# Layers 0 and 2 in plain fp32 instead of split fp32r, and the modulation computed with its weights stationary

**Trace summary.** The page is one execution under the profiler, slowest core; times in us unless marked ns, Lnnn a source line. Parts: engine busy times, 40 slices in busy tenths (PEclk is TensorE's granted clock), DMA queues, the critical chain, the costliest instruction groups (busy, mean ns, idle before and its releaser), DMA issues.

```text
span 317.4 us, 8327 instructions; the slowest of 8 cores (305.2 to 317.4 us)
## 1 busy us (share of the span) xinstructions
PE 296.8 (94%) x3352; PEld 254.3 (80%) x3352; DVE 194.1 (61%) x769; ACT 151.6 (48%) x340; POOL 58.5 (18%) x72
## 2 busy tenths in 40 slices
PE   3699999999999999999999999989899899999994
PEld 3259578877688789999888788978787788999994
DVE  6345266859889988779587837435915846135511
ACT  4215356455423853530256553945386256453730
POOL 4202079304320013000041003030202200021000
PEclk9757799999999999999999999999999955899999
DMA  5894356200120000030390000000000000000000
GB/s 84 185 251 130 102 142 182 62 3 2 42 77 2 2 2 3 3 106 2 100 307 7 2 2 1 2 2 3 0 2 3 0 2 3 0 2 0 21 0 19
DMA packets 10310, 14.76 MB, mean 47 GB/s; under 512 B 2520, under 2 KB 6576, under 8 KB 10144
## 3 DMA queue, kind: packets, MB, share of 16 engines
q1 hardware_dynamic: 10272, 14.24, 16.7%
HBM read 13.93 MB, written 0.31 MB: 45 GB/s over the span
## 4 chain that ended last, share of the span: by engine, by line
PE 55%; issue 18%; DVE 17%; ACT 2%; DMA 2%; POOL 2%; SPq 1%; POOLq 0%; DVEq 0%
PE p_S L1833 11%; PE p_B L1819 8%; PE p_B L1970 6%; DVE s_MX L1495 5%; PE p_B L1825 4%; DMA s_Pm<-in_mod 2%; PE p_B L2085 2%; PE p_B L1925 2%; DVE s_pC L1740 2%; PE p_B L1841 2%; PE p_S L1916 2%; PE p_B L1843 2%; DVE s_pC L1733 1%; PE p_B L1900 1%; ACT s_H L1245 1%
## 5 line engine op out<-in xcount | busy, mean ns | idle before, releaser
L1833 PE MATMUL p_S<-s_eye 128*128 128x128 bf16 x1011 | 71.6, 229 | 3.0 <-DMA s_eye<-in_eye 2.6
L1833 PEld LDWEIGHTS p_S<-s_eye 128*128 128x128 bf16 x1011 | 63.9, 103 | 8.7 <-DMA s_eye<-in_eye 2.8
L1495 DVE TENSOR_REDUCE s_MX<-p_S 128x4 f32<-128x512 f32 x48 | 31.0, 684 | 3.0 <-PE p_S L1888 2.9
L1970 PE MATMUL p_B<-s_pC,s_H 128*128 128x144 f32 (+1 forms) x240 | 31.8, 288 | 0.2 <-ACT s_H L1245 0.2
L1245 ACT ACTIVATE s_H<-p_B,s_pC 128x256 f32<-128x256 f32 (+1 forms) x48 | 21.9, 475 | 20.8 <-PE p_B L1819 20.5
L1970 PEld LDWEIGHTS p_B<-s_pC,s_H 128*128 128x128 f32 (+1 forms) x240 | 30.1, 190 | 0.7 <-ACT s_H L1245 0.5
L1191 ACT ACTIVATE s_Pm<-p_S 128x1024 f32<-128x1024 f32 x24 | 24.2, 1024 | 10.9 <-PE p_S L1916 10.6
L1061 POOL TENSOR_TENSOR s_s<-s_s,s_half 128x32 f32<-128x32 f32 x4 | 21.7, 5435 | 30.0 <-DVE s_s L1463 30.0
L1065 POOL TENSOR_TENSOR s_X<-s_X,s_GA 128x144 f32<-128x144 f32 x12 | 6.0, 498 | 97.4 <-DVE s_GA L1524 97.4
L1833 PE MATMUL p_B<-s_eye 128*128 128x128 bf16 x287 | 20.7, 222 | 0.5 <-DVE s_OC L1515 0.4
L1740 DVE SCALAR_TENSOR_TENSOR s_pC<-s_pC 128x240 f32<-128x240 f32 (+14 forms) x60 | 19.2, 320 | 2.1
(11 more groups left out here) (314 smaller groups left out, 630.8 us busy)
## 6 DMA issues: line engine op xcount, KB each, us to landing
s_pC<-in_rotw SPq DMA_DIRECT2D x8, 256.0 KB, 2.6
s_SG<-in_main SPq DMA_DIRECT2D x6, 288.5 KB, 4.2
s_GATE<-gates SPq DMA_DIRECT2D x3, 576.0 KB, 4.4
s_pC<-in_pack SPq DMA_DIRECT2D x1, 1450.0 KB, 7.1
s_SGS<-in_mains SPq DMA_DIRECT2D x6, 180.3 KB, 5.2
s_pC<-in_mod SPq DMA_DIRECT2D x2, 432.0 KB, 5.0
s_pC<-in_pack SPq DMA_DIRECT2D x2, 362.5 KB, 7.6
s_pC<-in_rott SPq DMA_DIRECT2D x8, 64.0 KB, 2.6
```

Of the source, the lines that this page charges most:

```text
L1495: e.tensor_reduce(MX[n % 2][:, 4 * q:4 * q + 4], bank["s1", (n, q // 2)][:, 512 * (q % 2):512 * (q % 2) + 512].rearrange("p (h k) -> p h k ...
L1833: e.matmul(bk[:, 0:128], warm, warm, start=True, stop=True)
L1970: ins = e.matmul(bk[:, 256 * i2:256 * i2 + C], hb[0:n, c, 128 * t:128 * t + 128], w2[l][0:n, 5 * x + c, :], start=(c == 0), stop=(c == 4))
```

**Timings so far.**

- time, median of 3 runs: 315.38 us (315.18 to 315.94)
- profiled execution, its own time and its span: 319.19 us, 317.4 us
- spans of the eight cores: 305.2, 311.8, 314.9, 314.0, 305.4, 317.4, 311.8, 314.0 us
- mean granted TensorE clock of the same: 0.981, 0.954, 0.955, 0.955, 0.981, 0.939, 0.954, 0.949
- busy, slowest core: TensorE, VectorE, ScalarE, GpSimd: 296.8, 194.1, 151.6, 58.5 us
- of TensorE, the `hum` matmuls (line 1833): 71.6 us into one PSUM tile, 20.7 us into the others (1298 matmuls)
- VectorE, low parts of the activations (lines 1451, 1453, 1557, 1559): 2.5 us each, 6 each
- VectorE, low parts of the weights (lines 1418, 1419): 577 columns: 12 in 9.0 us; 432: 4 in 2.4 us; 144: 6 in 1.8 us; 63: 4 in 0.8 us
- ScalarE, high parts of the activations (lines 1133, 1135, 1221, 1223): 2.4, 2.4, 2.4, 2.5 us, 6 each
- ScalarE, high parts of the weights (lines 1117, 1118): 577 columns: 12 in 8.0 us; 432: 4 in 2.2 us; 144: 6 in 1.8 us; 63: 4 in 1.0 us
- span in 40 slices, granted clock: `9757799999999999999999999999999955899999`

**Computes.**

```python
# x: 32 x 128 x 144, cond: 32 x 144; three transformer layers (0, 2, 3) around a rotation (1)
# layer 0 and layer 2
mod = silu(cond) @ w_mod + b_mod                  # six blocks of 144: shift, scale, gate, twice
xn  = ln(x) * (1 + sc_msa) + sh_msa
q, k, v = split(xn @ w_qkv + b_qkv)               # 16 heads of 9; layer 0 also normalises q and k per head
x = x + g_msa * (softmax(q k^T / 3) v @ w_proj + b_proj)
xn2 = ln(x) * (1 + sc_mlp) + sh_mlp
x = x + g_mlp * (gelu(xn2 @ w1 + b1) @ w2 + b2)   # 144 -> 576 -> 144
# layer 1: x + (x U)(R - 1) U^T, U from the QR of P (144 x 64), R = expm of a skew 64 x 64 matrix per sample
# layer 3: as layer 2, but a mixture of 4 experts, of which the two with the largest gate logits count
```

**Patch.** Layers 0 and 2 keep their weights and activations in fp32 as they are and take two fp32 matmuls per product; layer 3 stays split. The modulation's weights become the stationary operand, in blocks of 128 and 80 columns with the padding and the added one already in them, so that shift and scale come out with channels on partitions; only the gates are still computed in rows. The small first loads are one packed tile, the layer 0 modulation weights come in halves (attention first), and x in two parts. The planner's DMA model and its constants, those for the `hum` matmuls among them, are new, and so is the place of most steps.

```diff
 SGC = 577
 LAY = (0, 2, 3)
+PLAIN = (0, 2)
 NE = {0: 1, 2: 1, 3: 4}
 FCOLS = {l: NE[l] * FF + (4 if l == 3 else 64) for l in LAY}
+NPU, NPM = len(PLAIN) * B // 2, len(PLAIN) * B // G
 NA = len(LAY) * B
...
 
 
 PIECES = []
-for l_, part_, width_ in ((0, "q", 432), (0, "f", FCOLS[0]), (2, "q", 432), (2, "f", FCOLS[2]), (3, "q", 432),
-                          (3, "f", FCOLS[3])):
-    step_ = 144 if (l_, part_) == (0, "q") else SGC
-    PIECES += [(l_, part_, c, min(step_, width_ - c)) for c in range(0, width_, step_)]
+for l_, part_, width_ in ((3, "q", 432), (3, "f", FCOLS[3])):
+    PIECES += [(l_, part_, c, min(SGC, width_ - c)) for c in range(0, width_, SGC)]
 
 
...
@@ -250,12 +250,12 @@
 
 ISSUE = {"md": (600, 1700), "od": (640, 1800), "oc": (670, 1800), "oa": (435, 1700), "ob": (565, 1200), "ga": (490, 2000)}
 
-RATE, EACH = 250, 500
+RATE, EACH, RINGS = 280, 400, 4
 
 
 
 CHAIN = "na", "nb", "lx", "ly", "lz", "lu"
-RESERVED = {"dve": 495}
+RESERVED = {"dve": 11}
 
...
@@ -263,8 +263,8 @@
 
 
 
-HUM = 55, -227
-WARM, MORE, FORCE = 1.0, 1.104, 12
+HUM = 55, -250
+WARM, MORE, FORCE = 1.0, 1.254, 14
 HUMP = -112
...
-                count += 1
+                flow()
+                flows.append([parts[e][s][k].size, parts[e][s][k].signals, parts[e][s][k].land])
+                flow()
+            else:
+                for x in parts[e][s][k].signals:
+                    events.append((now + HOP[e], count, e, x))
+                    count += 1
             running[e], doing[e] = False, (s, k + 1)
             if k + 1 == len(parts[e][s]):
                 doing[e] = None
...
-W2 = 31.082
...
-SQ = -59.13
-LU = -1.0
-LATE = 108.16
-AGE = 17
-BASE0 = -19.387
-BASE3 = 125.817
-STEP0 = 0.096
-STEP2 = 0.05
-STEP3 = 0.034
-PAIR0 = 1.177
+MOD0M = -13.663
+E1 = -13.141
...
+LU = 0.001
+LATE = 105.096
+AGE = 475
+BASE0 = -14.907
...
+STEP0 = 0.076
+STEP2 = 0.062
+STEP3 = 0.054
+PAIR0 = 0.659
...
-MOD3 = -10.0
+MOD3 = 19.174
 RX0 = 0.0
-PAIR = 2.704
-MLP2 = 1.578
...
     for j, (l, part, c0, c) in enumerate(PIECES):
-        s = {(0, "q"): -29.0, (0, "f"): -2.0}.get((l, part), {0: W2, 2: W2, 3: W3}[l]) + 0.01 * j
+        s = W3 + 0.01 * j
         put(s - 0.5, "wd", j)
         if c0 == 0:
-            put(s - 0.5, "pk", l, part)
-        for k, stage in enumerate(("wc", "wt", "wl")):
-            if stage != "wc" or j < 2:
-                put(s + 0.001 * k, stage, j)
+            put((s if part == "q" else W3P) - 0.5, "pk", l, part)
+        for k, stage in enumerate(("wt", "wl")):
+            put(s + 0.001 * k, stage, j)
+    for l in PLAIN:
+        for part in "qf":
+            s = {(0, "q"): -29.5, (0, "f"): WF0}.get((l, part), W2)
+            put(s, "wp", l, part)
+            put(s, "pk", l, part)
+    put(-29.0, "wc")
 
...
-            for l in (0,):
-                e.dma_start(MODS[l][0][0][:, 0:864], a[f"mod{l}"][0:128]).then_inc(SEM[f"d_mod{l}"], 16)
-                e.dma_start(MODS[l][0][1][0:32, 0:864], a[f"mod{l}"][128:160]).then_inc(SEM[f"d_mod{l}"], 16)
-            xr = a["x"].rearrange("b t c -> t b c")
-            e.dma_start(X[:], xr).then_inc(SEM["d_x0"], 16)
-            e.dma_start(half[:], a["half"]).then_inc(SEM["d_small"], 16)
-            e.dma_start(gqk[:], a["gqk"].rearrange("a (h d) -> a h d", d=HD).to_broadcast([128, 32, HD])).then_inc(SEM["d_small"], 16)
+            for k in range(2):
+                e.dma_start(X[:, 2 * k:2 * k + 2, :], xr[:, 2 * k:2 * k + 2, :]).then_inc(SEM[f"d_x{k}"], 16)
             for stage, i in steps["sp"]:
-                if stage == "mw" and i[0]:
+                if stage == "mw" and i[0] == 0:
+                    e.dma_start(gqk[:], a["gqk"].rearrange("a (h d) -> a h d", d=HD).to_broadcast([128, 32, HD])).then_inc(SEM["d_small"], 16)
+                    e.dma_start(Pm[0][:, 416:1120], a["mod0"][0:128, 416:1120]).then_inc(SEM["d_modm"], 16)
+                    e.dma_start(Pm[1][0:32, 416:1120], a["mod0"][128:160, 416:1120]).then_inc(SEM["d_modm"], 16)
+                elif stage == "mw":
...
-                    w.wait_ge(*at("mod_cp", k, 1))
-                    e.dma_start(gsc[l], MODS[l][1][:, 0:864].rearrange("p (k c) -> p k c", c=C)[:, G_A:G_M + 1:G_M - G_A, :]).then_inc(
-                        SEM[f"d_gs{l}"], 16)
+                    w.wait_ge(*at("mod_cp", k))
+                    e.dma_start(gsc[l], MR[l].rearrange("p (k c) -> p k c", c=C)).then_inc(SEM[f"d_gs{l}"], 16)
                 elif stage == "mh":
...
+                    l, part = i
+                    t, lo, c = (WQ[l], 0, 432) if part == "q" else (WF[l], 432, FCOLS[l])
+                    n = 128 if i == (0, "q") else 80
+                    landed = SEM["d_pc2" if i == (2, "f") else f"d_w{part}{l}"]
+                    e.dma_start(t[:, 0, :], a[f"main{l}"][:, lo:lo + c]).then_inc(landed, 16)
+                    e.dma_start(t[0:n, 1, :], a[f"mains{l}"][0:n, lo:lo + c]).then_inc(landed, 16)
                 elif stage == "ed":
...
                     w.wait_ge(*sg_landed(j))
-                    if l == 0 and part == "q" and c0 < 2 * C:
-                        w.wait_ge("wc", c0 // C + 1)
-                    if l == 2 and part == "f":
-                        w.wait_ge("up", UPS[NG - 1, 0, 4])
                     e.copy(W_[0][:, r], SG[:, k, o:o + c]).then_inc(SEM["wh"], 1)
                     e.copy(W_[2][:, r], SGS[0:80, k, o:o + c]).then_inc(SEM["wh"], 1)
                 elif stage == "xe":
...
-                    l = i[0]
-                    k = LAY.index(l)
-                    mr, mrs = MODS[l][1:]
-                    w.wait_ge(*at("mod_cp", k, 1))
-                    if l == 3:
-                        w.wait_ge(*at("mod_t", 1))
+                elif stage == "mv":
+                    l, hf = i
+                    w.wait_ge(*at("mod_mm", LAY.index(l), hf))
+                    for t, q in ((MT1[l], 0), (MT2[l], 2 * B)):
+                        n = t.shape[0]
...
-                    k = LAY.index(l)
-                    w.wait_ge(*at("mod_t", k))
-                    bv = bank["mo", i][:, 0:256].rearrange("p (k c) -> p k c", k=4)
-                    link(e.tensor_copy(MT1[l][:, :, :], bv[:, :, 0:B]))
-                    e.tensor_copy(MT2[l][:, :, :], bv[0:80, :, 32:32 + B]).then_inc(SEM["mod_tv"], 1)
+                    link(e.tensor_scalar(JW[:, :, :], JW[:, :, :], 1.0 / HD, None, ALU.mult))
                     after()
-                    link(e.tensor_scalar(MT1[l][:, 1:4:2, :], MT1[l][:, 1:4:2, :], 1.0, None, ALU.add))
-                    w.wait_ge(*at("mod_tv", k))
-                    e.tensor_scalar(MT2[l][:, 1:4:2, :], MT2[l][:, 1:4:2, :], 1.0, None, ALU.add).then_inc(SEM["mod_ok"], 1)
...
-                    c = slice(432 * hf, 432 * hf + 432)
-                    e.matmul(bk[0:B, 0:432], sT1[:, :], wm[0][:, c], start=True, stop=False)
-                    n = 32 if l == 0 else 80
-                    e.matmul(bk[0:B, 0:432], sT2[0:n, :], wm[1][0:n, c], start=False, stop=True).then_inc(SEM["mod_mm"], 1)
-                elif stage == "mo":
+                    if l == 0:
+                        w.wait_ge("d_modm" if hf else "d_mod0", 32)
+                    else:
+                        w.wait_ge(f"d_mod{l}", 48)
+                    bk = take(stage, i)
+                    c = 416 * hf
+                    blocks = [(128, c + 128 * q, B * q) for q in range(2)] + [(80, c + 256 + 80 * q, 2 * B + B * q) for q in range(2)]
+                    for n, c, o in blocks:
+                        e.matmul(bk[0:n, o:o + B], WK[l][0][:, c:c + n], sT1[:, :], start=True, stop=False)
+                        ins = e.matmul(bk[0:n, o:o + B], WK[l][1][:, c:c + n], sT2[0:32, :], start=False, stop=True)
+                    ins.then_inc(SEM["mod_mm"], 1)
+                elif stage == "mm":
                     l = i[0]
-                    k = LAY.index(l)
-                    mr, mrs = MODS[l][1:]
-                    bk = take(stage, i)
-                    w.wait_ge(*at("mod_cp", k, 1))
...
-                        e.transpose(bk[:, 64 * q:64 * q + B], mr[:, C * kind:C * kind + 128], eye[0:B, 0:B])
-                        ins = e.transpose(bk[0:80, 64 * q + 32:64 * q + 32 + B], mrs[:, q, :], eye[0:B, 0:B])
-                    ins.then_inc(SEM["mod_t"], 1)
+                    w.wait_ge("sil", 2)
+                    w.wait_ge(*(("d_modm", 32) if l == 0 else (f"d_mod{l}", 48)))
+                    bk = take(stage, i)
+                    e.matmul(bk[0:B, 0:2 * C], sT1[:, :], WGT[l][0], start=True, stop=False)
+                    e.matmul(bk[0:B, 0:2 * C], sT2[0:32, :], WGT[l][1], start=False, stop=True).then_inc(SEM["mod_mg"], 1)
                 elif stage == "xt":
                     n = i[0]
                     u, k = n // 2, n % 2
...
-                    w.wait_ge(*at("xsl", u))
-                    w.wait_ge(*at("wl", last_piece(l, "q")))
```

(93 more changed lines are left out.)

244 lines of the change are left out of this document (115 added, 129 removed).

**Outcome.** Slower: a run takes 3.2% more time than it did.

| | before | after |
|---|---|---|
| time, median of 4 runs each | 315.66 us (315.18 to 316.76) | 325.46 us (324.11 to 328.61) |
| ratio after / before | | 1.0315, 95% interval 1.018 to 1.045: slower |
| spans of the eight cores, profiled execution | 305.2 to 317.4 us | 319.4, 326.6, 322.0, 322.7, 327.0, 321.4, 322.5, 323.4 us |
| mean granted clock of the eight cores | 0.939 to 0.981 | 0.889 to 0.905 |
| `hum` matmuls, slowest core | 1298 | 893 |

What follows compares the result with a forecast made beforehand. It took a chain through TensorE, VectorE and ScalarE as the bound, VectorE limiting from 90 to 110 us; 315.4 - 4 (start) - 6 (VectorE, ScalarE) + 4 (TensorE) - 4 (clock) = 305.4 us, predicted as 305.5 us, range 297 to 313.

Steps and rivals of the forecast that it cites:

- the clock's term: Slowest core, half-clock stretches at 20 to 25 and 260 to 270 us: more idle matmuls and denser fp32 save about 4 us.
- The path: Start of the kernel, where the chain waits for the modulation until 24.6 us: making it earlier gives back about 4 us.
- VectorE and ScalarE: Splitting and casting work removed, some 16 us on VectorE and 14 us on ScalarE: together they give 6 us.
- The fp32 products: TensorE, plain fp32 in place of split fp32r: 0.90 us per two matmuls of 256 columns, 4 us added on the chain.

Runs made afterwards that it cites:

- E1: Not a run: a planner constant, exchanged only together with others; the code of before with the constants of after took 328.76 us.

**Why the prediction was wrong.**

The kernel got slower, 315.7 to 325.5 us, because of the constants that were changed along with the arithmetic, those that place the steps in the engines' lists. Given to the old code, they alone lengthened the mean span of a core by 12.2 us (309.0 to 321.2 us; the time from 319.3 to 328.8 us). The new code with the old constants took 317.1 us against 319.3 us for the kernel before on the same chip, its mean span 311.2 against 309.0 us. The new code itself (arithmetic, loads and the planner's DMA model together) costs 2.2 ± 2.8 us in the mean span under the old constants: no gain of more than about 0.6 us, and no loss of more than 5. The prediction had no term for the new places of the steps; the constants entered it only as more idle matmuls, for a gain of 4 us by the clock. It reckoned the arithmetic and took the order of the work as given. That is the step that failed most, and the clock's term with it, which came out with the wrong sign.

**The path.** I read from the trace of before that the chain at the start waits for the modulation, which ended at 24.6 us, and gave 4 us for making it earlier. It did come earlier, by 14 us, to 10.6 us. But it feeds layer 0, and layer 0 did not set the end: before, it was done at 135 us on the mean of the cores, and the rotation, which everything later needs, at 158 us. The path is the Newton steps of a QR on TensorE, then an LU factorisation of 64 steps on VectorE, then the rotation that is made from both. After, the QR ended as early as before (55.8 against 55.1 us), LU began 6.5 us later and took 3.6 us longer, and the rotation was done 10.4 us later; from there to the end both kernels take nearly the same (153.7 and 154.6 us). The 11 us lie ahead of the rotation. Of LU's 6.5 us, 5.8 arise in the short serial stretch behind the QR, which took 7.6 us before and 13.4 us after, most of it at half clock. Where the new constants were given to the old code the loss had another split: LU began 8.9 us late but took 5.6 us less, and 3.1 us more passed from LU to the rotation and 3.6 us more behind it.

**VectorE and ScalarE.** I expected some 16 us less of VectorE's work and 14 of ScalarE's, and 6 us of it on the chain. The busy time of the slowest core fell by 15.7 us (194.1 to 178.4) and 10.0 us (151.6 to 141.6), so the first amount was right and the second 4 us too large. Within LU's stretch VectorE's busy time fell from 70.5 to 66.5 us (mean of the cores), and LU got longer all the same, 89.4 against 85.8 us, as the waits in it grew from 10.9 to 19.0 us. LU needs TensorE at its three panel borders, for two transposes, a product and a broadcast, and its waits for these grew from 3.1 to 10.5 us. On one core VectorE waits 7.5 us for these transposes in two waits (the longer 5.4 us) and 0.6 us in a third, where before it had one wait of 0.4 us, and 1.8 us for the broadcasts. The two transposes last 0.4 us, but in TensorE's list they stand behind layer 0's scores, the rotation's weights and 27 idle matmuls, which took from 85.8 to 90.5 us. The new constants alone did not bring this about: with the old code under them LU's waits for its own matmuls were 3.6 us, and with the new code under the old constants 4.0 us. An engine works its list in order, so work taken from VectorE shortens the chain only if the chain's steps on the other engines are ready sooner too. In layers 2 and 3 the relief did come through with the old constants: from the rotation to the end the new code took 149.5 us against 153.7. The same run paid it back ahead of the rotation, where LU was 7.5 us longer than before, with 23.1 us of waits in it, 4.0 of them for its own matmuls and the rest for results of other work that stood ahead of LU's steps in VectorE's list.

**The fp32 products.** Their size was right: 0.90 us forecast for the two matmuls of 256 columns, and in the trace pairs begin 0.87 us apart, at 129.19, 130.05 and 130.92 us. I put 4 us of them on the chain. The new code as a whole costs 2.2 ± 2.8 us with the old constants, so the single share could not be read off.

```profile
130.05 0.59 PE L1984 MATMUL p_B<-s_FM,s_WF 128*128 128x256 f32 x2
130.49 0.59 PE L1986 MATMUL p_B<-s_FM,s_WF 80*128 80x256 f32 x2
130.92 0.60 PE L1984 MATMUL p_B<-s_FM,s_WF 128*128 128x256 f32 x2
```

**The clock.** I gave 4 us for fewer stretches at half clock, from "more idle matmuls and denser fp32". It went the other way. The idle matmuls fell from 1298 to 893, though the constant `MORE` rose, and the mean granted clock of a core fell from about 0.96 to 0.90 in the profiled executions, with 65.7 us at 0.50 in place of 25.9 us. Between 37 and 47 us all eight cores went to 0.50 (1.2 GHz) and stayed there to 65 to 70 us, where a core of before stood at 1.00 with 113 records of TensorE in 10 us; after had 63. The profile shows TensorE busy for 10.00 of 10 us in that stretch, so the busy time of a profile does not tell whether the clock is held. Ahead of the fall ran fp32 matmuls on 64 columns and 27 rows. By the Trainium skill, "TensorE: Matmul & The Clock Gate", section "What's actually happening", the throttled clock is the default, and recent activity of TensorE lifts it. The trace agrees as to the two levels, 0.50 and 1.00. The number of idle matmuls does not tell the clock either: the new code under the old constants had 1048 of them and a mean clock of 0.958, the old code under the new constants 1252 and 0.932.

How much of the loss is the clock's is open, and it may be all of it. Cores of one kernel run the same list and differ in their clocks: in the kernel before, each 0.01 of mean clock goes with 2.6 us of span. By that price the kernel before would take 325.2 us at the 0.908 of the new one, which took 320.5 us; 312.1 us at the 0.958 of the new code with the old constants, which took 311.2 us; and 319.0 us at the 0.932 of the old code with the new ones, which took 321.2 us. In the profile of before LU begins at 58.7 to 61.1 us on the five cores with at most 3.4 us of half clock ahead of it, and at 67.5 to 69.5 us on the three with 17 us or more; in the new kernel all cores had 27 us or more and it began at 66.0 to 70.9 us. That ties LU's late start to the clock. What is not shown is that the lower clock makes the whole loss and does not in part follow from the longer waits.

Adding idle matmuls with every other instruction kept in its order was meant to test it and did not settle it. With 58 the clock held from 40 to 70 us on seven of eight cores and LU began 5 us sooner; there was then more half clock between 71 and 130 us, and the mean span was 321.9 against 320.5 us. With 174 the clock rose to 0.935 and the mean span to 325.2 us, with 393 to 0.960 and 331.1 us. The added matmuls take time themselves, an estimated 3.2, 9.7 and 22 us at 56 ns each, and they stand ahead of the QR's own: with 174 of them the QR ended at 58.2, with 393 at 60.4 us, and with the old constants at 49.3. So this way of holding the clock does not pay; what the kernel would take if the clock were held at no cost was not measured.

**Which constants.** Putting back the old reserve for the chain, the age and the idle-matmul constants, with the new places kept, made it worse: 337.6 us, mean span 329.6 against 320.5 us. So with the new places these do not carry the loss. The places do (`ROT`, `SQ`, `LU`, `E1`, `BASE0` and their like), together or one of them: with the other group as it was, they made the mean span 329.6 in place of 311.2 us. The old places with the other group new were not run. Layer 0 shows the places most plainly: it ends at 135 us before and at 124 us in the new code with the old constants, but at 158 to 159 us in either code with the new ones, beside LU to its end. Which single constant does it was not run. That LU's late matmuls are what lengthened it is read from the waits of the trace; no run moved them alone.

**What to carry to other kernels.**

When a diff changes both the arithmetic and the numbers that order the work, treat the order as a change of its own, with its own term and a wide one, and exchange the two by halves before explaining anything: the new numbers on the old code, and the old on the new. Ask of each saving whether it lies on the chain that sets the end; here 14 us were gained at the start for a layer that had 13 us to spare or more, and the saving in VectorE turned into waiting for a few short matmuls that stood late in TensorE's list. Before counting on a held clock, look where the idle matmuls stand in both programs, not only how many there are, and where they are added to hold it, reckon their own time and look at what stands behind them. Before calling the clock innocent or guilty, set the spans of single cores against their clocks.

**What the runs showed of the hardware that was not expected.**

- TensorE's records can fill a stretch (10.00 of 10 us) while the granted clock stays at 0.50, on all eight cores, with thin fp32 matmuls; with 89 to 122 records in 10 us, idle ones among them, it stood at 1.00 between 40 and 60 us in the kernels that held it there.
- Holding the clock in one stretch was followed by more half clock later: with 58 idle matmuls a core was back at 1.00 from 40 to 70 us and then at 0.50 for 30.8 us between 71 and 123 us, where the kernel without them had 20.5 us between 78 and 126 us.
- Among the cores of one kernel the span follows the mean clock closely: 2.6 us per 0.01 in the kernel before (309 us long), 2.1 to 3.0 us in the others.
- The clock differs between cores and between executions of one program. The kernel before took 309.6 to 324.8 us in seven executions on one chip and 313.6 to 327.0 us on another, while the span averaged over the cores stayed within 304.9 to 312.0 us. Differences of 1% were only to be read from that average.
